# Two early plans instead of one in a routed-expert kernel

### What does this kernel compute?

```python
# x: (4, 512, 128), 2048 tokens; ctx: (4, 77, 96)
x = x + tanh(g_xattn) * cross_attention(layernorm(x), ctx, Wq, Wk, Wv, Wo, bo)   # 8 heads of 64
h = layernorm(x).reshape(2048, 128)
probs = softmax(h @ Wr)                       # 8 experts
e = argmax(probs);  p = max(probs)            # one expert for each token
x = x + tanh(g_ffn) * p * (gelu(h @ W1[e] + b1[e]) @ W2[e] + b2[e])     # 128 -> 512 -> 128
```

### Which lines change?

The early plan now counts the first 10 token tiles and names three expert tiles. A second early plan counts 14 token tiles and names four more, with a count, a semaphore for its scatters and small tables of its own. The last plan names the remaining 16. The steps of both early plans are interleaved with the router's steps on VectorE, and the first two expert tiles are normalised before the last plan begins. The ranks of the last group but one go ahead of the last tile's attention matmuls. GpSimd inverts that group's deviations before the scatters of the group ahead of it. Thirteen warm-up matmuls (two, three and eight) become seven (five and two).

```diff
-    TE = 12
-    NE = TE - (E - 1)
+    TA, TE = 10, 14
+    NA, NE = TA - (E - 1), TE - (E - 1)
+    NB = NE - NA
...
-        RUNS = ((0, 3), (3, NE)) + tuple((j, j + 3) for j in range(NE, NJ, 3))
+        RUNS = ((0, NA), (NA, NE)) + tuple((j, min(j + 3, NJ)) for j in range(NE, NJ, 3))
...  # loads (SP)
-            rows_at = where(0, 0, NE)
-            sp.wait_ge(early_scattered, 16 * TE)
+            rows_at = where(0, 0, NA)
+            sp.wait_ge(early_scattered, 16 * TA)
             load_rows(0, rows_at[0])
             load_rows(1, rows_at[1])
-            for j in range(2, NE):
+            for j in range(2, NA):
                 load_w1(j, w1_at[j])
                 load_rows(j, rows_at[j])
+            sp.wait_ge(more_step, MORE_EXPERTS)
+            w1_at = where(NA, 1, NB)
+            load_w1(NA, w1_at[0])
+            load_w1(NA + 1, w1_at[1])
+            sp.wait_ge(more_step, MORE_ROWS)
+            rows_at = where(NA, 0, NB)
+            sp.wait_ge(more_scattered, 16 * (TE - TA))
+            load_rows(NA, rows_at[0])
+            load_rows(NA + 1, rows_at[1])
+            for i in range(2, NB):
+                load_w1(NA + i, w1_at[i])
+                load_rows(NA + i, rows_at[i])
...  # GpSimd
-                if (g := group_of(t - 2)) is not None and t < T - 1:
+                if (g := group_of(t - 2)) is not None:
                     invert_std2(g)
...
             g = len(GROUPS) - 2
-            invert_std2(g)
-            scatter(GROUPS[g][0], g)
+            for i in range(GROUPS[g][1]):
+                scatter(GROUPS[g][0] + i, g)
             invert_std2(g + 1)
-            scatter(GROUPS[g][0] + 1, g)
...  # ScalarE, TensorE
-                if j + 2 < NJ and j + 2 != NE:
+                if j + 2 < NJ and j + 2 not in (NA, NE):
                     rows_turned(j + 2)          # TensorE: turn_rows(j + 2)
                 if j + 1 < NJ:
                     hidden_values(j + 1)
-                if j + 2 == NE:
+                if j + 2 in (NA, NE):
                     rows_turned(j + 2)
...  # TensorE
-            warm_up(2)
+            ranks(len(GROUPS) - 2)
             attend(T - 1)
-            pe.wait_ge(early_step, EARLY_COUNTED)
-            ranks(len(GROUPS) - 2)
-            warm_up(3)
+            warm_up(5)
             ranks(len(GROUPS) - 1)
...
-            warm_up(8)
...
+            warm_up(2)
             pe.wait_ge(w2_in, 16)
             turn_rows(0)
             turn_rows(1)
...  # VectorE
+            plan_early_experts()
             g = len(GROUPS) - 1
-            plan_early_rows()
+            residual(T - 3)
...              # steps of the first early plan between router steps
+            full_tiles()
             own_place(g - 1)
+            count_full_tiles()
             sum_exps(g - 1)
+            free_rows()
             invert_sum(g - 1)
+            add_up_free()
             gate(g - 1)
+            pass_experts()
             residual(T - 1)
+            choose_more()
...
             count_tokens(g)
-            own_rank(g)
-            own_place(g)
...
+            count_more()
...
+            normalise_tile(0)
+            need_more()
+            nc.vector.tensor_tensor(taken[:, :], more_rows[:, 1:E + 1], more_rows[:, 0:E], ALU.subtract).then_inc(taken_ready, 1)
+            own_rank(g)
+            normalise_tile(1)
+            own_place(g)
...              # the last plan
             plan(nc.vector.tensor_copy(cnt[:, :], counts))
+            need()
             scale_logits(g)
-            need()
             plan(nc.vector.reduce_sum(ntiles[:, :], above[:, :, :], AX))
...
-            sum_exps(g)
             need()
-            normalise_tile(0)
-            normalise_tile(1)
...
             assert steps[0] == ROWS_PLANNED
+            normalise_tile(3)
...
             need()
             assert steps[0] == PLAN_STEPS
-            normalise_tile(3)
```

More of the change, by code:

```diff
@@ L98, in flamingo_block @@
         tile_edge = sb("tile_edge", [P, T])
-        tile_no = sb("tile_no", [P, NE])
+        tile_no = sb("tile_no", [P, NA])
         tile_row = sb("tile_row", [P, NF])
@@ L134, in flamingo_block @@
         place_i = sb("place_i", [P, T], I32)
-        early_above = sb("early_above", [P, E, TE])
+        early_above = sb("early_above", [P, E, TA])
         full = sb("full", [P, E])
         early_cum = sb("early_cum", [P, E])
[L140 to L145, removed]
-        early_rows = sb("early_rows", [P, E + 1])
+        early_passed = sb("early_passed", [P, NA, E - 1])
+        early_picked = sb("early_picked", [P, NA, E - 1])
+        early_expert = sb("early_expert", [P, NA])
+        early_first = sb("early_first", [P, NA])
+        early_at = sb("early_at", [P, NA])
+        early_start = sb("early_start", [P, NA])
+        early_rows = sb("early_rows", [P, E + 1])
+        early_taken = sb("early_taken", [P, E])
+        taken_change = sb("taken_change", [P, E - 1])
+        more_row = sb("more_row", [P, NB])
+        more_above = sb("more_above", [P, E, TE])
+        more_full = sb("more_full", [P, E])
+        more_free = sb("more_free", [P, E])
+        more_gain = sb("more_gain", [P, E - 1])
+        more_cum = sb("more_cum", [P, E])
+        more_passed = sb("more_passed", [P, NB, E - 1])
+        more_picked = sb("more_picked", [P, NB, E - 1])
+        more_expert = sb("more_expert", [P, NB])
+        more_first = sb("more_first", [P, NB])
+        more_at = sb("more_at", [P, NB])
+        more_taken = sb("more_taken", [P, E])
+        more_rows = sb("more_rows", [P, E + 1])
         taken = sb("taken", [P, E])
@@ L192, in flamingo_block @@
         EARLY_COUNT = bank[:, MISC, 4 * E:5 * E]
+        MORE_COUNT = bank[:, MISC, 5 * E:6 * E]
         def exp_sums(t):
@@ L229, in flamingo_block @@
             "rank_ready", "place_ready", "placed", "lscaled_ready", "lexp_ready", "lsum_ready", "inv_ready", "gate_ready")
-        scattered, early_scattered = sems("scattered", "early_scattered")
+        scattered, early_scattered, more_scattered = sems("scattered", "early_scattered", "more_scattered")
         cnt_ready, plan_step, early_cnt, early_step = sems("cnt_ready", "plan_step", "early_cnt", "early_step")
-        taken_ready = sem("taken_ready")
-        EARLY_COUNTED, EARLY_EXPERTS, EARLY_ROWS, EARLY_STEPS = 1, 6, 12, 14
+        taken_ready, more_cnt, more_step = sems("taken_ready", "more_cnt", "more_step")
+        MORE_COUNTED, MORE_EXPERTS, MORE_ROWS, MORE_STEPS = 4, 11, 15, 19
+        EARLY_COUNTED, EARLY_EXPERTS, EARLY_ROWS, EARLY_STEPS = 1, 6, 11, 14
         erows_in, w1_in = semk("erows_in"), semk("w1_in")
@@ L262, in ranked_before @@
             return sum(t0 + n + 2 < t for t0, n in GROUPS)
-        RUNS = ((0, 3), (3, NE)) + tuple((j, j + 3) for j in range(NE, NJ, 3))
+        RUNS = ((0, NA), (NA, NE)) + tuple((j, min(j + 3, NJ)) for j in range(NE, NJ, 3))
         assert RUNS[-1][1] == NJ
         def offsets(eng, table, lo, hi):
-            if lo < NE:
+            if lo < NA:
                 eng.wait_ge(early_step, EARLY_STEPS)
+            elif lo < NE:
+                eng.wait_ge(more_step, MORE_STEPS)
             else:
@@ L316, in _ @@
             load_w1(0, w1_at[0])
-            w1_at = w1_at + where(1, 1, NE - 1)
+            w1_at = w1_at + where(1, 1, NA - 1)
             load_w1(1, w1_at[1])
             sp.wait_ge(early_step, EARLY_ROWS)
-            rows_at = where(0, 0, NE)
-            sp.wait_ge(early_scattered, 16 * TE)
+            rows_at = where(0, 0, NA)
+            sp.wait_ge(early_scattered, 16 * TA)
             load_rows(0, rows_at[0])
             load_rows(1, rows_at[1])
-            for j in range(2, NE):
+            for j in range(2, NA):
                 load_w1(j, w1_at[j])
                 load_rows(j, rows_at[j])
+            sp.wait_ge(more_step, MORE_EXPERTS)
[10 more added lines that the diff above has]
+                load_rows(NA + i, rows_at[i])
             sp.wait_ge(plan_step, EXPERTS_PLANNED)
@@ L337, in _ @@
             for j in range(NE + 3, NJ, 3):
-                w1_at, rows_at = where(j, 1, 3), where(j, 0, 3)
-                for i in range(3):
+                n = min(3, NJ - j)
+                w1_at, rows_at = where(j, 1, n), where(j, 0, n)
+                for i in range(n):
                     load_w1(j + i, w1_at[i])
@@ L365, in _ @@
             count_up(tile_edge[:, :], P, T)
-            count_up(tile_no[:, :], 1, NE)
+            count_up(tile_no[:, :], 1, NA)
             count_up(tile_row[:, :], P, NF)
@@ L372, in _ @@
             nc.gpsimd.memset(early_rows[:, 0:1], 0.0).then_inc(consts, 1)
+            nc.gpsimd.memset(more_rows[:, 0:1], 0.0).then_inc(consts, 1)
             nc.gpsimd.memset(drop[:, 0:NE], 0.0).then_inc(consts, 1)
@@ L404, in scatter @@
                                              bounds_check=E * REGION - 1, oob_is_err=False)\
-                    .then_inc(early_scattered if t < TE else scattered, 16)
```

(168 more changed lines are left out.)

### What does the profiler show before the change?

How to read it: one execution, slowest core, us unless ns; L and a number is a source line. 1 busy time by engine, 2 the same in 40 slices (tenths; PEclk the granted TensorE clock), 3 DMA queues, 4 the chain that set the end, 5 groups by cost and what they waited for, 6 DMA issues and landing times.

```text
span 140.2 us, 3390 instructions
## 1 busy us (share of the span) xinstructions
PE 122.1 (87%) x878; PEld 103.4 (74%) x878; DVE 91.7 (65%) x407; ACT 86.8 (62%) x425; POOL 72.1 (51%) x101
## 2 busy tenths in 40 slices
PE   7997999969999999999958749997999999999800
PEld 2564767658888888888848414995999999999800
DVE  0057967976989898988796889764555565455500
ACT  0365496733998989898994006674666677666500
POOL 7023033064457787878885754444454555544540
PEclk9999999999999999999999986999999999999996
DMA  3898999000000000000000457437966858571000
GB/s 87 211 284 180 193 291 251 12 0 0 0 0 24 19 22 24 24 19 19 19 22 24 129 131 251 153 105 181 255 172 207 225 187 223 138 205 37 23 0 0
DMA packets 15138, 15.24 MB, mean 109 GB/s; under 512 B 3355, under 2 KB 10495, under 8 KB 15120
## 3 DMA queue, kind: packets, MB, share of 16 engines
q1 hardware_dynamic: 12768, 12.62, 34.2%
q0 software_dynamic: 1248, 2.14, 4.5%
q10 hardware_dynamic: 1104, 0.27, 0.8%
HBM read 12.34 MB, written 3.13 MB: 110 GB/s over the span
## 4 chain that ended last, share of the span: by engine, by line
PE 64%; DVE 10%; issue 7%; POOL 7%; DMA 5%; SPq 2%; DVEq 0%; ACT 0%; POOLq 0%
PE bank L741 14%; PE bank L750 14%; PE bank L577 10%; PE bank L550 6%; DMA x_sb<-in_x_dram 5%; PE bank L552 5%; PE bank L564 4%; PE bank L667 3%; POOL expert_rows L402 3%; PE bank L619 2%; PE bank L591 2%; PE bank L733 2%; POOL probs L385 2%; POOL out_dram L434 2%; DVE stats L778 1%
## 5 line engine op out<-in xcount | busy, mean ns | idle before, releaser
L463 ACT ACTIVATE probs<-bank,negmax 128x77 f32<-128x77 f32 x128 | 36.2, 390 | 3.1 <-DVE negmax L854 3.0
L511 ACT ACTIVATE hid<-bank,w_sb 128x128 f32<-128x128 f32 x92 | 26.2, 368 | 14.0 <-PE bank L741 12.3
L434 POOL DMA_INDIRECT out_dram<-eout,token_i x23 | 22.6, 981 | 23.3 <-issue 15.4
L463 ACT ACTIVATION_READ_ACCUMULATOR probs<-bank,negmax 128x1 f32 x128 | 30.4, 244 | 0.0
L385 POOL TENSOR_TENSOR probs<-probs,rsum 128x616 f32<-128x616 f32 x16 | 19.4, 1212 | 14.1 <-DVE rsum L866 13.0
L741 PE MATMUL bank<-exT,w_sb 128*128 128x128 f32 x184 | 24.5, 276 | 0.3 <-ACT exT L504 0.3
L750 PE MATMUL bank<-w_sb,hid 128*128 x184 | 24.2, 275 | 0.0
L741 PEld LDWEIGHTS bank<-exT,w_sb 128*128 128x128 f32 x184 | 22.3, 192 | 0.5 <-ACT exT L504 0.5
L750 PEld LDWEIGHTS bank<-w_sb,hid 128*128 128x128 f32 x184 | 22.3, 192 | 0.0
L577 PE MATMUL bank<-vw,probsT 128*128 128x136 f32 (+1 forms) x160 | 21.3, 280 | 0.1
L402 POOL DMA_INDIRECT expert_rows<-rows,place_i x16 | 16.5, 1029 | 8.1 <-DVE rows L956 5.4
(11 more groups left out here) (143 smaller groups left out, 188.7 us busy)
## 6 DMA issues: line engine op xcount, KB each, us to landing
w_sb<-in_W1b_dram SPq DMA_DIRECT2D x23, 258.0 KB
erows<-expert_rows SPq DMA_DIRECT2D x23, 66.0 KB
x_sb<-in_x_dram SPq DMA_DIRECT2D x4, 256.0 KB, 6.9
expert_rows<-pad SPq DMA_DIRECT2D x8, 66.0 KB, 3.6
b_bc<-in_L_ffn_b_dram SPq DMA_DIRECT2D x1, 512.0 KB, 5.4
out_dram<-eout,token_i POOLq DMA_INDIRECT x23
wqT<-in_Wq_t_dram ACTq DMA_DIRECT2D x1, 256.0 KB, 4.1
wo_sb<-in_L_xattn_Wo_dram SPq DMA_DIRECT2D x1, 256.0 KB, 7.1
```

What stands on the lines that cost most here:

```text
L434: nc.gpsimd.indirect_dma_start(out_rows, bass.IndirectOffsetOnAxis(token_i[:, k:k + 1], 0), eout[:, k, :], None, bounds_check=NTOK - 1, oo ...
L463: step = nc.scalar.activation(probs[:, s, h * L:(h + 1) * L], src, ACT.Exp, bias=negmax[:, s, h:h + 1], accum_out=exp_sums(t)[:, h:h + 1])
L511: nc.scalar.activation(hid[:, k % 2, c, :], bank[:, 2 + k % 2, c * P:(c + 1) * P], ACT.Gelu, bias=w1_sb[:, k, F + c:F + c + 1]).then_inc(h ...
```

### How fast was the old version?

| | before |
|---|---|
| time, median of 3 runs | 143.74 us (142.4 to 144.08) |
| time of the profiled execution | 141.94 us |
| span of the profiled execution | 140.2 us |
| TensorE matmul (PE) busy | 122.1 us, 87% |
| VectorE (DVE) busy | 91.7 us, 65% |
| ScalarE (ACT) busy | 86.8 us, 62% |
| GpSimd (POOL) busy | 72.1 us, 51% |
| mean granted TensorE clock | 0.979 |

### Faster or slower?

The kernel now needs 0.84% more time.

| | before | after |
|---|---|---|
| median | 142.43 us (21 runs, 141.92 to 144.18) | 143.67 us (21 runs, 142.9 to 145.24) |
| ratio of after to before, 95% interval | | 1.0084 (1.0052 to 1.0117) |
| profiled execution, its span | 141.94 us, 140.2 us | 144.52 us, 142.8 us |

The change made the kernel about 0.8% slower, some 1.2 us, clear of its interval. So the traces show where the time goes, and the size is taken from the ratio. The 143.74 us given for the kernel before ahead of the forecast was the median of three executions.

A forecast was written before the change was run, and what follows sets the result against it. The prediction took the hand-over from attention to the 23 expert tiles to bound the kernel. Clock 1.7, new border 0.4 and sooner buffers and loads -1.0 gave about +1.1 us on 143.74: 144.8 us, range 141.6 to 147.4.

The forecast's parts named there:

- The start of the stream: First expert matmul, behind ScalarE's Gelu table load: starts at about 87.2 us, as now, so no gain.
- The forecast slip of the scaled logits: Last router step ahead of the Gelu table load: two normalisations (0.68 us) go ahead of the logits, about 0.6 us later.
- The additional steps on VectorE: About twenty small steps interleaved with waiting router steps: the last expert counts come at about the same moment.
- The clock: TensorE at the hand-over: with six fewer warm-ups, 3.4 us at the low level falls on expert tiles, about +1.7 us.
- The break: TensorE at the last plan's first tile: about 1.2 us beyond its matmuls, the same two tiles later, so 0.
- the new border: After three expert tiles: a transposition and copy in the open, about +0.4 us.
- What the rest gives back: Expert stage: buffers and loads arriving sooner may give back about 1 us.
- the strongest case against the forecast: At the hand-over: clock stays up, stream starts at 85.5, the break disappears; about 140.8 us.

### Why was the prediction right?

The forecast was about 1.1 us more than before, and 1.2 us (0.7 to 1.7) were measured. The main cause is the one that it named: TensorE's clock over the first expert tiles, which cost about 2.2 us, less about 1.0 that the rest of the change gave back. That the sum came within 0.1 us is luck in part: the clock's cost was put 0.5 us too low and the gain of the rest 0.4 too low, and one right size had another cause than the one given.

**The start of the stream: right.** The forecast was that loading and transposing rows earlier gains nothing, since the first copy of transposed rows waits behind the Gelu table load on ScalarE. The first expert matmul started at 87.18 us before and at 87.17 after, though its rows were normalised 1.7 us sooner; TensorE waited 2.88 us for that copy. Before, the copy had waited 0.61 us for rows that were transposed behind the eight warm-ups; with two warm-ups there and nothing else changed the stream started 0.7 us sooner behind the last token count. The change could have had this 0.7 us, and lost it again on the path through ScalarE. The forecast slip of the scaled logits by 0.6 us was 0.7 (84.30 to 85.01), but not for the reason given, two normalisations put ahead of them: the logits stood waiting for GpSimd, whose inversion of the last group's deviations (84.19, 0.72 us) came after two scatters (81.59 and 82.89, 0.99 and 0.97 us) where it had come after one.

**The additional steps on VectorE: right.** The last token count began at 82.67 us before and at 82.56 after, with the second plan between the router's steps.

**The clock: right in kind, the low stretch twice as long.** The forecast was that, with six warm-ups fewer, a stretch of 3.4 us at the low level falls on expert tiles and costs 1.7 us. In the profiled execution it was 6.8 us, nearly all of it on expert tiles, and the first eight matmuls took 2.08 us instead of 1.16. With dummy matmuls put into both of TensorE's waits at the hand-over (five more ahead of the last ranks, twelve ahead of the first expert matmul) the changed kernel's clock stayed at the full level, the fourth tile came 2.65 us sooner, and the ratio to before went from 1.0084 to 0.9931: the clock cost about 2.2 us (1.4 to 3.0, so 1.7 is not excluded; 1.6 by the medians alone). With eight warm-ups cut to two and no other change, the kernel before became 0.5% slower (0.13 to 0.89), and its low stretch went from 3.4 to 6.8 us. From its first tile to its fourth it then took 7.14 us instead of 5.30; the changed kernel took 8.30, and 5.64 with both waits filled. The Trainium skill ("TensorE: Matmul & The Clock Gate", section "What's actually happening") says that the clock follows how busy TensorE has lately been, with 1.2 and 2.4 GHz as its two states; this case's rows agree, with 0.50 and 1.00 granted and a fall at about 86.6 us, after TensorE had run nothing since 84.3.

**The break and the new border: one too pessimistic, one right.** The forecast let the break in TensorE's work at the last plan's first tile cost the same, 1.2 us, two tiles later. After the change TensorE's idle time there was 0.59 us, against 0.95 before, and with both waits filled it was 1.59; so it is not a fixed price. The new border after three tiles was put at 0.4 us. With the clock held, the fourth tile comes 0.45 us later behind the last token count than in the kernel before, 0.11 of which it had at the first tile; that fits.

**What the rest gives back: right in sign.** With the clock held, the changed kernel is by its ratio 0.7% (0.3 to 1.1) faster than before, about 1.0 us, so all but the clock gains that much together; the forecast put 0.4 of cost and 1.0 of gain there, 0.6 net. By the medians alone it is 0.33 us (142.27 against 142.6). Where the gain comes from is not shown, and no trace shows the gain itself. The one trace with the clock held has a long break (1.59 us) ahead of its eighth tile, reaches its ninth 1.0 us later behind the last token count than before, and is no shorter (span 140.7 against 140.2); its execution took 142.4 us where the quickest took 141.42. In that break the engines that read TensorE's results start about 1 us after the recorded end of its matmuls, and what held them no trace here shows.

So the strongest case against the forecast, a clock that stays up, was a real one: by the ratio it brings the kernel under the time before, but it took seventeen more dummy matmuls. Eight warm-ups ahead of the transpositions, as many as before the change, did not hold it: they ran at the full level in 1.89 us where before they had filled 3.4, and the clock fell within the first expert tile. It would not have come with an earlier start, since the table load sets that.

### What carries over to other kernels?

Data that is ready sooner moves nothing if another engine's in-order queue gates the first use; here a table load, behind one last small step of the stage before, left the start at 87.17 us against 87.18. The time gained upstream then becomes idle time of TensorE, and in this kernel the idle time ahead of its densest stretch was paid for by the clock after it, with about 2 us. So when warm-up matmuls are moved or cut, look at the granted clock over the first real work, and try filling every wait ahead of it: here filling the last one alone moved the low stretch onto the fillers and delayed the start by 1.3 us.

### What did the hardware show unexpectedly?

The early plan's prefix sum, an 8-element scan on VectorE, took 1.25 us in the changed kernel and 0.17 before. Its new place is beside a GpSimd multiply, and it ends with it. Timeline after, and before:

```profile
74.07 1.22 POOL L420 TENSOR_TENSOR probs<-probs,rsum 128x616 f32<-128x616 f32 x1
74.08 1.25 DVE L849 TENSOR_TENSOR_SCAN early_cum<-ones,full 128x8 f32<-128x8 f32 x1
```
```profile
76.48 0.17 DVE L810 TENSOR_TENSOR_SCAN early_cum<-ones,full 128x8 f32<-128x8 f32 x1
```

The Trainium skill ("SBUF — State Buffer", section "SBUF: two separate sides") has a port pair that VectorE and GpSimd share: a VectorE step with two SBUF inputs blocks while a GpSimd step that reads SBUF holds it. The scan has two such inputs, and these rows agree, with 1.1 us of delay. In the kernel before, the step that marks the tokens' experts took 0.78 us beside the same multiply (at 71.99) and 0.17 beside a scatter (at 82.46). The scan stands on the chain that ended last, yet the last token count was not later for it; what the start would be without the delay was not tried.

Further, the clock fell while TensorE was busy, about 1.5 us after a sparse stretch had ended: in the changed kernel with only the wait for ScalarE filled it was at 1.00 until about 85.9 us and then low for 3.4 us, though matmuls ran almost without a gap from 84.4 on.
